# A two-layer decoder block on one core: attention reordered, and norms by exp(±½ ln) instead of a square root

## What was changed

The roots: ScalarE computes ln(var + eps) and then exp(-½ ·) into `rstd`, for layer 1's first norm also exp(½ ·) into `sd`; VectorE's reciprocal goes. The table set for both is loaded ahead. The order of the work: context 1 is transposed before the routing is inverted, value products 1 go between the first gathered rows, and value gates 0 and 1 before layer 0's experts. Behind the experts, gates 2 and 3 go before value products 2 and 3. The bias of values 2 and 3 and all of quad 0's sum go from GpSimd to VectorE. In the loop the next norm comes before the softmax's shares are turned, and the output product of a quad comes one round later.

```diff
             def root(n, q):
                 act.wait_ge(var_ready, VAR[n, q])
                 m = place(n, q)
-                act.activation(sd[:, m, :], mv[:, m, :, 1], ACT.Sqrt, bias=c("eps")).then_inc(sd_ready, 1)
+                act.activation(lnv[:, m, :], mv[:, m, :, 1], ACT.Ln, bias=c("eps")).then_inc(ln_ready, 1)
+                act.wait_ge(ln_ready, VAR[n, q])
+                act.activation(rstd[:, m, :], lnv[:, m, :], ACT.Exp, scale=-0.5).then_inc(sd_ready, 1)
+                if n == 2:
+                    act.activation(sd[:, m, :], lnv[:, m, :], ACT.Exp, scale=0.5).then_inc(root2_ready, 1)
...
             evac0(1, E - 1, range(CT))
...
+            act.preload_act_table_set("natural_log_exp_and_others")
...
+            split1(win_in[1], 16, win_hi[1], piece_in)
             context_out(2)
             context_out(3)
-            split1(win_in[1], 16, win_hi[1], piece_in)
-            values_out(2)
-            values_out(3)
...
             for t in range(NQ):
                 rows_turned(t)
                 if t >= 1:
                     exponents(t - 1)
+                if t + 1 < NQ:
+                    root(2, t + 1)
+                else:
+                    root(3, 0)
                 queries_out(t)
+                if t + 1 < NQ:
+                    normalise(2, t + 1, xn[:, 0])
+                else:
+                    last_norm(0)
                 if t >= 1:
                     shares_turned(t - 1)
-                if t + 1 < NQ:
-                    root(2, t + 1)
-                if t >= 2:
-                    root(3, t - 2)
-                if t + 1 < NQ:
-                    normalise(2, t + 1, xn[:, 0])
-                if t >= 2:
-                    last_norm(t - 2)
...
             pool.wait_ge(gates_ready, 1)
-            value_bias(2)
-            share(0)
-            value_bias(3)
             for q in range(1, NQ):
                 share(q)
...
                 dve.wait_ge(sd_ready, VAR[n, q])
                 m = place(n, q)
-                link(dve.reciprocal(rstd[:, m, :], sd[:, m, :]))
...
                 dve.wait_ge(y_in[q], 32)
                 for k in range(K):
-                    for b in range(QB - 1):
+                    for b in range(QB - 1 if q else QB):
...
-                dve.wait_ge(share_done, q + 1)
+                if q:
+                    dve.wait_ge(share_done, q)
+
-            value_gates(0)
-            value_gates(1)
             masks()
             split1(0, win_hi[1], win_lo[1], piece_in)
             value_gates(2)
             value_gates(3)
...
+            def values_joined(q):
+
+                dve.wait_ge(evac_ready, EV1["v", q])
+                dve.tensor_tensor(vv[:, q * QB:(q + 1) * QB, :],
+                                  flat(values_at(q)[:, :, :]).rearrange("p (b d) -> p b d", b=QB),
+                                  bvb[:, :].unsqueeze(1).broadcast_to([P, QB, D]), ALU.add).then_inc(v_ready, 1)
...
             joined(0)
+            values_joined(2)
             coefs(2, 0)
             for t in range(NQ):
                 if t + 1 < NQ:
                     joined(t + 1)
                 if t >= 2:
+                    attended(t - 2)
+                if t + 1 < NQ:
+                    coefs(2, t + 1)
+                else:
+                    coefs(3, 0)
+                if t == 0:
+                    values_joined(3)
+                if t >= 2:
                     norm_stats(3, t - 2)
                     chosen(t - 2)
-                if t + 1 < NQ:
-                    coefs(2, t + 1)
-                if t >= 2:
-                    coefs(3, t - 2)
+                row_terms(t)
                 highest(t)
                 if t >= 1:
                     shares(t - 1)
                     mixed_logits(t - 1)
-                    attended(t - 1)
...
             values(0)
+            context(1)
             invert(0)
-            values(1)
+            value_gates(0)
+            value_gates(1)
...
             for pair in range(PAIRS):
-                xt0(0, 0, 0, pair)
+                xt0(0, 0, 0, pair, between=lambda t: values(1, [t]) if t < QB else None)
+            pe.wait_ge(vg_ready, 2)
             pe.wait_ge(evac_done, EV1["v", 1])
...
             pe.wait_ge(hid0_used, E * STEPS0 + 2)
-            value_gates(0)
-            value_gates(1)
             context(2)
             context(3)
             value_gates(2)
+            value_gates(3)
             values(2)
-            value_gates(3)
             values(3)
...
                 if t == 0:
-                    pe.wait_ge(evac_done, EV1["v", NQ - 1])
+                    pe.wait_ge(v_ready, NQ - 1)
...
             for t in range(NQ):
                 rows_turned(t)
+                if t >= 2:
+                    attended(t - 2)
                 queries(t)
                 router(1, t)
                 if t >= 1:
                     shares_turned(t - 1)
                 scores(t)
                 if t >= 1:
                     pe.wait_ge(evac2_done, EV2["pT", t - 1])
-                    attended(t - 1)
                     mixed(t - 1)
+            attended(NQ - 2)
```

More of the change, by code:

```diff
@@ L151, in build @@
         sd = sb("sd", [P, 1 + 3 * NQ, QB])
+        lnv = sb("lnv", [P, 1 + 3 * NQ, QB])
         rstd = sb("rstd", [P, 1 + 3 * NQ, QB])
@@ L238, in xn3 @@
         def xn3(q):
-            return 0 if q == NQ - 2 else 1
+            return 1 - q % 2
         def yk(q, k):
@@ L255, in build @@
         v_ready = sem("v_ready")
+        a_done, row_read = sem("a_done"), sem("row_read")
         wv_in, wg_ready, x1_ready, vg_done, vg_ready = (sem(n) for n in (
@@ L258, in build @@
         var_ready, sd_ready = sem("var_ready"), sem("sd_ready")
+        ln_ready, root2_ready = sem("ln_ready"), sem("root2_ready")
         coef_ready, xn0_ready, wide_ready, pad_ready = (sem(n) for n in (
@@ L301, in build, with turned_at @@
         EV1 = {at: k + 1 for k, at in enumerate((
-            ("cT", 0), ("w", 0), ("xT", 0), ("xT", 1), ("xT", 2), ("xT", 3), ("wv", 0), ("cT", 1),
-            ("v", 0), ("v", 1), ("cT", 2), ("cT", 3), ("v", 2), ("v", 3)))}
+            ("cT", 0), ("w", 0), ("xT", 0), ("xT", 1), ("xT", 2), ("xT", 3), ("wv", 0), ("v", 0),
+            ("cT", 1), ("v", 1), ("cT", 2), ("cT", 3), ("v", 2), ("v", 3)))}
         def values_at(q):
-            return PB if q == NQ - 1 else PC
+            return PB if q == 2 else PC
+        def turned_at(q):
+            return PA if q == NQ - 1 else PB
         def rows_at(q):
@@ L317, in vg_at @@
         def vg_at(q):
-            return PA[:, q % 2, 0:QB * E]
+            return (PA, PD)[q // 2][:, q % 2, 0:QB * E]
         EV2 = {}
@@ L517, in share @@
                     ins.then_inc(pool_chain, 1)
-                    pool.wait_ge(pool_chain, q * K + k + 1)
+                    pool.wait_ge(pool_chain, (q - 1) * K + k + 1)
                     ins = pool.tensor_tensor(xs[:, n, :], xs[:, n, :], rows[k], ALU.add)
@@ L533, in _ @@
             pool.wait_ge(rows_ready, 2)
-            for n, parts in ((0, 1), (1, NQ - 1)):
-                pool.wait_ge(xn_out1[n], 16 * parts)
+            for n in range(2):
+                pool.wait_ge(xn_out1[n], 16 * NQ // 2)
             pool.wait_ge(gate_out, 16)
@@ L543, in gate1 @@
                 pool.tensor_tensor(at, xg1[j % 2][:, D + 1:D + 2], second[:, j:j + 1], ALU.mult)                    .then_inc(pool_chain, 1)
-                pool.wait_ge(pool_chain, NQ * K + j + 1)
+                pool.wait_ge(pool_chain, (NQ - 1) * K + j + 1)
                 pool.tensor_tensor(at, at, xg1[j % 2][:, D:D + 1], ALU.add).then_inc(slot_gate_ready, 1)
@@ L601, in context_out @@
                 act.wait_ge(evac_ready, EV1["cT", q])
-                act.activation(context_at(q), PB[:, :, :], ACT.Copy).then_inc(evac_done, 1)
+                act.activation(context_at(q), turned_at(q)[:, :, :], ACT.Copy).then_inc(evac_done, 1)
             def weights_out():
@@ L647, in _ @@
             value_weights_out()
-            context_out(1)
             def values_out(q):
@@ L707, in _ @@
             values_out(0)
+            context_out(1)
             for k in range(DC):
@@ L715, in _ @@
             act.activation(warm[:, 0:1], c("eps"), ACT.Gelu)
-            values_out(1)
             act.sem_inc(y0_evac, 2)
@@ L719, in _ @@
                 xt0(0, pair)
+                if pair == 1:
+                    values_out(1)
             hid0(0, first=True)
@@ L766, in last_norm @@
             def last_norm(q):
-                if q >= 1:
-                    act.wait_ge(xn_out1[1], 16 if q < NQ - 1 else 16 * (NQ - 2))
+                if q >= 2:
+                    act.wait_ge(xn_out1[xn3(q)], 16)
                 normalise(3, q, xn[:, xn3(q)])
@@ L776, in _ @@
                     exponents(t - 1)
+                if t + 1 < NQ:
+                    root(2, t + 1)
+                else:
+                    root(3, 0)
                 queries_out(t)
+                if t + 1 < NQ:
```

(75 more changed lines are left out.)

## The computation

```python
x = x + jnp.tanh(g_xattn[0]) * _L0_xattn_ref(_layernorm(x), ctx, ctx)
x = x + jnp.tanh(g_ffn[0])   * _L0_ffn_ref(_layernorm(x), ...)      # 8 experts, 2 per token, capacity 640
x = x + jnp.tanh(g_xattn[1]) * _L1_xattn_ref(_layernorm(x), ctx, ctx, Wq, bq, Wk, bk, Wv, bv, mask, 1)
x = x + jnp.tanh(g_ffn[1])   * _L1_ffn_ref(_layernorm(x), ...)      # 8 experts, 2 per token, no capacity

def _L1_xattn_ref(query, key, value, ...):
    q, k, v = query @ Wq.T + bq, key @ Wk.T + bk, value @ Wv.T + bv
    qk = jnp.einsum('bqd,bkd->bqk', q, k) / scale                   # masked, causal
    return jnp.einsum('bqk,bkd->bqd', softmax(qk), v)
```

## Baseline

| | before |
|---|---|
| time, median of three runs | 636.62 us (635.83 to 637.9) |
| profiled execution: its time, and the span of its records | 638.16 us, 636.3 us |
| PE, DVE, ACT, POOL busy in the span | 546.7, 334.6, 317.1, 231.6 us |
| shares of the chain that ended last: PE, DVE, issue, ACT, DMA | 70%, 13%, 5%, 4%, 3% |
| ACT table loads: at the roots (L591), at the softmax (L756), elsewhere | 6, 4 and 5, of 1283 ns each |
| median from issue to landing: store to `y_rows` behind the last expert, fetch from it | 2.4, 4.3 us |

### Its profile

The page is one execution under the profiler, slowest core; times in us unless marked ns, Lnnn a source line. Parts: engine busy times, 40 slices in busy tenths (PEclk is TensorE's granted clock), DMA queues, the critical chain, the costliest instruction groups (busy, mean ns, idle before and its releaser), DMA issues.

```text
span 636.3 us, 12124 instructions
## 1 busy us (share of the span) xinstructions
PE 546.7 (86%) x3567; PEld 489.9 (77%) x3572; DVE 334.6 (53%) x829; ACT 317.1 (50%) x637; POOL 231.6 (36%) x262
## 2 busy tenths in 40 slices
PE   3798596999999999938887249999999999999991
PEld 1587396999999999825656138898899889899881
DVE  2878733665576652383656962545454544453530
ACT  3655433656576552334666513555554554554530
POOL 2300663355355533071000022454354444354441
PEclk9866798999999999678877559999999999999996
DMA  8934243254434533421021315344462545262221
GB/s 258 371 128 133 66 159 110 83 174 132 153 99 169 173 107 108 133 90 43 33 67 66 100 18 167 100 107 113 97 167 45 150 103 126 38 164 47 33 39 23
DMA packets 51727, 71.43 MB, mean 112 GB/s; under 512 B 7056, under 2 KB 43408, under 8 KB 51696
## 3 DMA queue, kind: packets, MB, share of 16 engines
q1 hardware_dynamic: 40752, 50.31, 24.3%
q0 software_dynamic: 10944, 20.76, 14.9%
HBM read 50.72 MB, written 20.33 MB: 112 GB/s over the span
## 4 chain that ended last, share of the span: by engine, by line
PE 70%; DVE 13%; issue 5%; ACT 4%; DMA 3%; SPq 1%; POOL 1%; DVEq 1%; ACTq 0%; POOLq 0%
PE PA L1507 24%; PE PD L1507 20%; PE PC L1507 8%; PE PC L1696 4%; PE PB L1366 3%; PE PB L1360 2%; PE PC L1366 2%; PE PA L1366 2%; DVE stats L874 2%; PE PB L1519 1%; DVE ys L1027 1%; PE PD L1366 1%; DVE xs L1160 1%; DVE wlo L1146 1%; DMA xg<-xn_rows,row_x 1%
## 5 line engine op out<-in xcount | busy, mean ns | idle before, releaser
L1507 PE MATMUL PD<-whi,hhi 128*128 128x256 f32 x420 | 122.9, 293 | 0.0
L1507 PE MATMUL PD<-wlo,hhi 128*128 128x256 f32 x420 | 118.7, 283 | 0.0
L1507 PE MATMUL PD<-whi,hlo 128*128 128x256 f32 x420 | 118.7, 283 | 0.0
L550 POOL DMA_INDIRECT out<-ys,row_o x35 | 55.8, 1595 | 107.0 <-DVE ys L1317 106.7
L1507 PEld LDWEIGHTS PD<-wlo,hhi 128*128 128x128 f32 x420 | 80.2, 191 | 0.0
L1507 PEld LDWEIGHTS PD<-whi,hlo 128*128 128x128 f32 x420 | 80.1, 191 | 0.0
L1507 PEld LDWEIGHTS PD<-whi,hhi 128*128 128x128 f32 x420 | 80.0, 190 | 0.1
L530 POOL DMA_INDIRECT xg<-xn_rows,row_x x38 | 39.1, 1030 | 96.8 <-DMA xn_rows<-gate_rows 80.1
L474 POOL DMA_INDIRECT xg<-xn_rows,row_x x45 | 44.8, 996 | 76.1 <-DVEq L1013 43.3
L832 ACT ACTIVATE hhi<-PC 128x512 fp32r<-128x512 f32 x70 | 38.0, 595 | 67.7 <-PE PC L1696 67.7
L827 ACT ACTIVATE xT<-PA 128x512 f32<-128x512 f32 x72 | 42.2, 598 | 50.0 <-PE PA L1507 49.7
(11 more groups left out here) (244 smaller groups left out, 1292.2 us busy)
## 6 DMA issues: line engine op xcount, KB each, us to landing
raw<-w SPq DMA_DIRECT2D x16, 1024.0 KB, 5.7
raw<-L_ffn_W_in SPq DMA_DIRECT2D x8, 1024.0 KB, 5.2
raw<-L_ffn_W_out SPq DMA_DIRECT2D x8, 512.0 KB, 3.6
y_rows<-ys SPq DMA_DIRECT2D x8, 512.0 KB, 8.1
xn_rows<-xn SPq DMA_DIRECT2D x8, 512.0 KB, 3.4
xs<-x SPq DMA_DIRECT2D x4, 512.0 KB, 6.9
cx<-ctx SPq DMA_DIRECT2D x4, 512.0 KB, 7.7
ys<-y_rows SPq DMA_DIRECT2D x4, 512.0 KB, 4.3
```

The source lines that it names most:

```text
L550: pool.indirect_dma_start(out, bass.IndirectOffsetOnAxis(ap=row_o[:, j:j + 1], axis=0), ys[:, j % 2, :], None, compute_op=ALU.add).then_in ...
L1507: mm = pe.matmul(dst, a[k], b[k], start=(first and k == 0 and a is lhs_hi and b is rhs_hi), stop=(last and k == n - 1 and a is lhs_lo))
```

## A guess before measuring

The prediction took two stretches to set the end: layer 0's last expert to the second attention's first transposition, and the attention's loop. Its terms: 636.6 - 11 - 5 + 0.5 = 621 us, range 614 to 629.

## Timing with the edit

New time over old: 0.9624, so faster.

The changed kernel takes 613.10 us (median; 610.42 to 616.72), the kernel before, beside it, 637.26 us: a ratio of 0.9624, 95% interval 0.9567 to 0.9682, or 24 us less. The forecast was 621 us, 614 to 629.

The account below looks back on a forecast made before the run.

Parts of the forecast that it names:

- I forecast 11 us there: From layer 0's last expert to the second attention's first transposition: TensorE goes on near 271.5 us, not 282.89, saving 11 us.
- rows at 261: Ahead of the second attention: the experts' rows, fetched after the last store near 252 us, could be had at about 261 us.
- 4 to 5: VectorE's sum of quad 0: eight pieces should take 4 to 5 us without GpSimd's first share and both biases.
- VectorE's pieces run slower beside it: VectorE's addition of the experts' rows: beside GpSimd's bias and shares 1293 ns a piece, against 481 ns alone.
- TensorE is busy 51.7 of 62 us there: Second attention's loop: TensorE's busy time, 51.7 of 62 us, was taken as limiting what could be saved.
- at most 10 us is to be had: Second attention's loop: upper limit of the saving, 10 us, drawn from TensorE's busy time.
- I took 5: Second attention's loop: saving put at 5 us, as the evacuation of the transposed rows stays in part.
- each norm waits for a table load of 1.28 us: Second attention's loop: each norm waits 1.28 us for a table load, and the next rows are normalised only behind it.
- 1 us at worst: Layer 0's start: early value products fit between the first gathers, at worst 1 us later.
- the tail behind the loop would not change: Tail of 345 to 377 us, behind the attention's loop: it has the same VectorE work.

## Review

### Why the prediction was right in its direction and too small

The main cause, with its numbers: the time fell by 24 us, half of it because the second attention's first transposition comes 20.9 us behind layer 0's experts in place of 32.6, and half because the loop behind it takes 46.1 us in place of 58.2. In the first half it is GpSimd's work and the value gates that no longer hold up VectorE's sum of quad 0. In the second it is the new order and norms, which take waits away from TensorE, and the clock that rises with them: the same matmuls of the loop take 42.9 us at a mean granted clock of 0.96 where they took 50.6 at 0.84. That the clock is a cause and not only a companion is shown by the old kernel with nothing but unread matmuls put into TensorE's idle time: it took 6.4 us less (630.85 against 637.25 us).

The first stretch, point by point. I forecast 11 us there, and 11.7 were measured; VectorE's sum of quad 0 started at 263.2 us where I had reckoned with rows at 261, and its eight pieces took 3.7 us where I had said 4 to 5. The size was right, but one of its reasons was not, and to that extent it was luck. I had said that GpSimd's work costs time because VectorE's pieces run slower beside it, as they did in the kernel before (7.5 us for six). With the value bias and one block of the sum back on GpSimd, the pieces ran before GpSimd began and took 0.43 us each, and still the kernel lost half of the whole gain, 12.3 us by the medians: VectorE waited 9.8 us for GpSimd, whose queue holds the value bias, and with it the value products, ahead of that block. In that run the stretch took 28.7 us; so what else the change does ahead of the loop, the place of the value gates among it, gives 3.9 of the 11.7 us, and GpSimd's part, once that is done, 7.9. In the kernel before, the two holds ended close together, VectorE's pieces at 277.9 us and GpSimd's part at 275.1, so that taking away one leaves the other. GpSimd's part taken away with the gates left in their old place was not run.

The step that failed is the one on the loop: "TensorE is busy 51.7 of 62 us there" and "so at most 10 us is to be had", from which I took 5. It read busy time as an amount of work. Part of it was the low clock, and that went with the idle time: the row that I read has the granted clock, 0.83, in its last columns, and I passed over it. The loop gave 12.1 us, of which 6.1 are the four query products alone, 20.7 us before and 14.6 after. I had named the waits that went (the table loads and the evacuation of the transposed rows); the clock's term I had put at nothing without a reason. When the clock is taken out, my 5 us are near: 6.4 us lie between the old loop with unread matmuls, mostly at the higher clock (52.5 us), and the new one (46.1 us).

Clock and waits feed one another, so the parts do not add up. The norms alone, in the old order, gave 6.6 us, the clock alone 6.4; with the loop's order put back 8.4 us were lost, with GpSimd's work put back 12.3; with square root and reciprocal put back in the new order 1.5 us by the medians, not clear of the noise. Nor does the higher clock come from an earlier start alone. With GpSimd's work put back the new loop began behind 7.96 us of idle TensorE and still took 47.9 us, 10.3 less than the old one, its four query products 17.2 us against 20.7: the order and the norms themselves keep the clock up in the later rounds. The table loads are the plainest case: with the norms changed alone 6.6 us went, where three loads had stood in the chain; in the new order they cost next to nothing, as they fill 2.6 us in which ScalarE waits for VectorE's statistics. My line that "each norm waits for a table load of 1.28 us" was true in the old loop from the third quad's norm on; the second quad's had no load ahead of it, the first quad's load lay in a wait, and of the new order the line said nothing.

The Trainium skill, in "TensorE: Matmul & The Clock Gate", Part 1, says that the lower clock is the default state and that activity lifts it. The rows here agree: 1.00, which is 2.4 GHz, in every stretch of 4 us of the changed kernel's loop but the two of one dip (0.76 and 0.82), and 0.50, which is 1.2 GHz, behind the idle 9.3 us of the kernel before (the last section has a fall with TensorE busy):

```profile
core 0: us, PE busy (x), PEclk, DMA share, GB/s
284.00:288.00 4.00, 2.89 (x8) 0.50 0.75 249
```

I had also put the cost of the early value gates and value products at 1 us at worst, and this stays open. Layer 0's experts started at 81.7 us, 3.2 later than before, and the gates took 6.9 us at a clock of 0.50 where they had taken 4.1. But in single executions of the other kernels that have the early gates the start lies between 77.1 and 81.2 us, and of those without between 76.7 and 79.0, and the experts' own time changed from 171.8 to 170.2 us. They end between 248.9 and 251.9 us with the early gates and between 248.9 and 250.8 without, so a cost of a microsecond could hide there; no run tells it apart. That the tail behind the loop would not change was right within 1 us: 18.3 us before, 19.2 after.

### What to carry to other kernels

Where the granted clock of a stretch is below 1, TensorE's busy time there is no floor: look for the same products elsewhere in the trace at the full clock, and sum with those. An idle stretch ahead of a chain of matmuls can then cost more than its length: with GpSimd's work put back the chain started 7.1 us later, and the first product behind it took 2.6 us longer. Before work is moved off an engine, look at what stands ahead of it in that engine's queue; it was that, and not the engine's speed, which held VectorE's sum here.

### What the runs showed of the hardware that had not been expected

The clock also fell while TensorE had work. In the changed kernel, behind a wait of 3.14 us and during the value gates, 32 matmul records of eight columns, the busy time by stretch reads:

```profile
core 0: us, PE busy (x) PEld busy (x) DVE busy (x) ACT busy (x) POOL busy (x), PEclk, DMA share, GB/s
256.00:260.00 4.00, 3.05 (x20) 3.06 (x21) 1.15 (x3) 1.81 (x2) 0.00 (x0) 0.78 0.52 162
260.00:264.00 4.00, 4.00 (x16) 3.78 (x17) 1.03 (x4) 0.00 (x0) 0.00 (x0) 0.50 1.02 328
264.00:268.00 4.00, 4.00 (x11) 3.15 (x10) 3.82 (x10) 0.00 (x0) 2.17 (x3) 0.50 0.11 37
268.00:272.00 4.00, 4.00 (x19) 3.50 (x18) 3.39 (x11) 1.95 (x6) 0.90 (x2) 0.94 0.81 262
```

TensorE is busy all of the time from 260 to 268 us at 0.50, and the level rises only during the value products; the first set of these took 6.6 us and the second 3.6. In the kernel before, the gates of quads 0 and 1 follow the last expert's product without a wait, at 250.28 us, and there too the clock fell with TensorE busy: the stretch from 252 to 256 us reads 4.00 of 4.00 us busy at 0.66, the one behind it 0.50.

A change of the table set cost ScalarE its load of 1.28 us and no more: in the kernel before, a load began at 304.94 us behind an activation that ended at 304.92, and the root followed at 306.23. The Trainium skill, in "ScalarE: Activation LUTs", section "What ACT_TABLE_LOAD costs", gives the same 1283 ns and some 1380 ns of drain beside it; no trace here shows the drain.
